# Expert results added into two planes by the scatter itself, in place of four stored groups

### What is the reference?

```python
    logits = h @ wg
    topv, topi = jax.lax.top_k(logits, TOP_K)          # TOP_K = 4 of 16 experts
    gate = jax.nn.softmax(topv, -1)
    weights = jnp.zeros_like(logits).at[bidx, sidx, topi].set(gate)
    a = jax.nn.silu(jnp.einsum('bsd,edh->bseh', h, w1)) * jnp.einsum('bsd,edh->bseh', h, w3)
    y = jnp.einsum('bseh,ehd->bsed', a, w2)
    moe = jnp.einsum('bsed,bse->bsd', y, weights)
    return x + moe
```

### What was edited?

There are now two tensors `y_store` of 1024 rows each (and 128 rows for empty slots). The first is preset with `x`, the second with zeros, by three stores on the sync queue behind the store of `h_store`. The scatter adds to what stands in HBM; even tiles go to the first tensor, odd tiles to the second. Scatter i waits until scatter i-2, which goes to the same tensor, has landed, and the first one waits for the preset stores. All four results of a token carry the same row number, which makes the calculation of the indices one operation shorter. At the end each quarter is two loads of 256 KB and one addition of the two planes, in place of two loads of 512 KB and four additions.

```diff
-YROWS = TOKENS * TOP_K + 1 + TILES * P
-PAIR_AT = (TOKENS * 2 + 1, 0)
+YROWS = TOKENS + P
...
-        def load_pair(eng, b, pair):
+        def load_sums(eng, b):
 
             at = slice(b * TB * D, (b + 1) * TB * D)
-            rows = y_store[PAIR_AT[pair]:PAIR_AT[pair] + 2 * TOKENS, :].rearrange("(j p t) d -> p j (t d)", j=2, p=P)
-            eng.dma_start(y_back[:, 2 * pair:2 * pair + 2, at], rows[:, :, at]).then_inc(*pair_landed(b, pair)[:2])
+            for i in range(2):
+                rows = y_store[i][0:TOKENS, :].rearrange("(p t) d -> p (t d)", p=P)
+                eng.dma_start(y_back[:, i, at], rows[:, at]).then_inc(fetched[1 + b], 16)
...
             sp.dma_start(h_store.rearrange("(p t) c -> p t c", p=P), hrow.bitcast(F32)).then_inc(h_stored, 16)
+            sp.wait_ge(total_ready, 1)
+            sp.dma_start(y_store[0][0:TOKENS, :].rearrange("(p t) d -> p t d", p=P), x[:, :, :]).then_inc(stored, 16)
+            sp.wait_ge(trash_made, 2)
+            sp.dma_start(y_store[0][TOKENS:, :], xn[:, 0, :]).then_inc(stored, 16)
+            sp.dma_start(y_store[1].rearrange("(n p) d -> p n d", p=P),
+                         xn[:, 0:1, :].broadcast_to([P, T + 1, D])).then_inc(stored, 16)
             for i in range(YBUF):
                 sp.wait_ge(y_sent[i], 16 * len(range(i, TILES, YBUF)))
-            for b in range(B):
-                load_pair(sp, b, 0)
+            for b in range(0, B, 2):
+                load_sums(sp, b)
...
+            pool.wait_ge(total_ready, 1)
+            nc.gpsimd.memset(xn[:, 0, :], 0.0).then_inc(trash_made, 1)
...
             def send(i):
+                if i == 0:
+                    pool.wait_ge(stored, 48)
+                if i >= 2:
+                    pool.wait_ge(y_sent[(i - 2) % YBUF], 16 * ((i - 2) // YBUF + 1))
                 pool.wait_ge(y_ready, i + 1)
-                nc.gpsimd.indirect_dma_start(y_store, bass.IndirectOffsetOnAxis(index[:, i:i + 1], 0),
-                                             y[:, i % YBUF, :], None).then_inc(y_sent[i % YBUF], 16)
+                nc.gpsimd.indirect_dma_start(y_store[i % 2], bass.IndirectOffsetOnAxis(index[:, i:i + 1], 0),
+                                             y[:, i % YBUF, :], None, compute_op=ALU.add)\
+                    .then_inc(y_sent[i % YBUF], 16)
...
-            nc.vector.tensor_scalar(signed, found, 0.0, -1.0, ALU.is_gt, ALU.mult)
             link(nc.vector.scalar_tensor_tensor(empty, found, 0.0, trash_ids, ALU.is_equal, ALU.mult))
-            link(nc.vector.tensor_tensor(source, signed, found, ALU.add))
-            link(nc.vector.tensor_scalar(source, source, TOKENS - 1, None, ALU.bitwise_and))
-            nc.vector.scalar_tensor_tensor(index, empty, 2.0 * TOKENS, found, ALU.add, ALU.add).then_inc(index_ready, 1)
+            nc.vector.tensor_scalar(source, found, -1.0, 0.0, ALU.add, ALU.max)
+            nc.vector.scalar_tensor_tensor(index, empty, -1.0, found, ALU.add, ALU.add).then_inc(index_ready, 1)
...
-                for pair in range(2):
-                    vec.wait_ge(*pair_landed(b, pair)[::2])
-                    for j in (2 * pair, 2 * pair + 1):
-                        last = nc.vector.tensor_tensor(x_flat[:, at], x_flat[:, at], y_back[:, j, at], ALU.add)
-                        if j < TOP_K - 1:
-                            link(last)
+                vec.wait_ge(fetched[1 + b], homes_of(1 + b) + 32)
+                last = nc.vector.tensor_tensor(x_flat[:, at], y_back[:, 0, at], y_back[:, 1, at], ALU.add)
                 last.then_inc(total_ready, 1)
```

More of the change, by code:

```diff
@@ L319, in build @@
         trash_ids = c6([TILES], I32)
-        signed = c6([TILES], F32)
         index = c6([TILES], I32)
@@ L336, in build @@
         picked = c6([NE], F32)
-        y_back = carver(0, TOP_K * T * D)([TOP_K, T * D], F32)
+        y_back = carver(0, 2 * T * D)([2, T * D], F32)
         ps = top.enter_context(nc.psum_tensor("ps", [P, 8, 512], F32))[:, :, :]
@@ L483, in build @@
         h_store = nc.dram_tensor("h_store", (TOKENS, HROW // 2), F32, kind="Internal").ap()
-        y_store = nc.dram_tensor("y_store", (YROWS, D), F32, kind="Internal").ap()
+        y_store = [nc.dram_tensor(f"y_store{i}", (YROWS, D), F32, kind="Internal").ap() for i in range(2)]
         block = top.enter_context(nc.Block())
@@ L703, in _ @@
                 ts = slice(b * TB, (b + 1) * TB)
-                sp.wait_ge(total_ready, b + 1)
+                sp.wait_ge(total_ready, b + 2)
                 sp.dma_start(outs[:, ts, :], x[:, ts, :]).then_inc(stored, 16)
-            sp.wait_ge(stored, 16 * B)
+            sp.wait_ge(stored, 16 * (B + 3))
         CONSTS = 12 * 16
@@ L886, in _ @@
             pool.wait_ge(src_ready, 10)
-            nc.gpsimd.iota(trash_ids, pattern=[[P, TILES]], base=2 * TOKENS + 1, channel_multiplier=1)\
+            nc.gpsimd.iota(trash_ids, pattern=[[0, TILES]], base=TOKENS + 1, channel_multiplier=1)\
                 .then_inc(trash_made, 1)
@@ L1164, in _ @@
                 act.wait_ge(y_sent[i], 16 * len(range(i, TILES, YBUF)))
-            for b in range(B):
-                load_pair(act, b, 1)
+            for b in range(1, B, 2):
+                load_sums(act, b)
         @block.vector
@@ L1655, in _ @@
             rms_scale(6)
-            nc.vector.tensor_tensor(x[:, T - TB:T, :], x[:, T - TB:T, :], xn[:, T - TB:T, :], ALU.add)
+            nc.vector.tensor_tensor(x[:, T - TB:T, :], x[:, T - TB:T, :], xn[:, T - TB:T, :], ALU.add)\
+                .then_inc(total_ready, 1)
             split_lo(4, ff_ln_w)
@@ L2310, in inputs_for @@
     token = T * p[:, None, None] + np.arange(T)[None, :, None]
-    route[:, 337:369] = (token + np.array((1, 1 + TOKENS, -TOKENS, -2 * TOKENS))).reshape(P, T * TOP_K)
+    route[:, 337:369] = np.repeat(token + 1, TOP_K, axis=2).reshape(P, T * TOP_K)
     route[:, 97:113] = 1 + P * np.arange(NE)
```

### What does the profiler show before the change?

The page is one execution under the profiler, slowest core; times in us unless marked ns, Lnnn a source line. Parts: engine busy times, 40 slices in busy tenths (PEclk is TensorE's granted clock), DMA queues, the critical chain, the costliest instruction groups (busy, mean ns, idle before and its releaser), DMA issues.

```text
span 771.3 us, 16440 instructions
## 1 busy us (share of the span) xinstructions
PE 615.5 (80%) x5410; PEld 424.7 (55%) x5410; DVE 565.0 (73%) x1914; ACT 439.4 (57%) x1221; POOL 486.6 (63%) x517
## 2 busy tenths in 40 slices
PE   0237997469788778788799889999998789999970
PEld 0114575246566554466577667677785346666640
DVE  5999659877877998877388668778875855555545
ACT  4923533049678753666567665776782237766640
POOL 1050556239989895498678869877743247777750
PEclk9778998799999988999899999999999989999995
DMA  9500040125555262023512422241242713333427
GB/s 305 203 1 1 10 140 16 55 82 165 165 164 164 83 206 83 1 56 56 96 22 49 93 46 42 43 83 28 55 166 100 328 58 99 107 107 106 105 86 272
DMA packets 80394, 78.04 MB, mean 101 GB/s; under 512 B 49280, under 2 KB 70528, under 8 KB 79680
## 3 DMA queue, kind: packets, MB, share of 16 engines
q1 hardware_dynamic: 74720, 62.30, 27.7%
q0 software_dynamic: 4512, 12.71, 5.7%
q10 hardware_dynamic: 1088, 2.10, 0.8%
HBM read 47.53 MB, written 18.55 MB: 86 GB/s over the span
## 4 chain that ended last, share of the span: by engine, by line
PE 41%; DVE 23%; POOL 14%; ACT 9%; issue 8%; DMA 3%; SPq 0%; ACTq 0%; DVEq 0%; POOLq 0%
PE ps L2235 8%; PE ps L1913 6%; ACT arena L1097 4%; PE ps L2135 4%; PE ps L2258 4%; POOL arena L863 3%; PE ps L2118 3%; PE ps L2151 3%; POOL arena L857 2%; PE ps L1970 2%; PE ps L1878 2%; DVE arena L1497 2%; POOL arena L798 1%; ACT arena L1005 1%; PE ps L1856 1%
## 5 line engine op out<-in xcount | busy, mean ns | idle before, releaser
L863 POOL TENSOR_TENSOR arena<-arena,tiny 128x512 f32<-128x512 f32 x64 | 95.3, 1489 | 57.7 <-DVE tiny L1608 57.5
L1097 ACT ACTIVATE arena<-arena,tiny 128x128 f32<-128x128 f32 (+1 forms) x256 | 112.5, 442 | 0.5
L1596 DVE CUSTOM_DVE_ANT_0 arena<-ps,causal 128x128 f32<-128x128 f32 (+1 forms) x256 | 75.9, 353 | 14.6 <-issue 14.6
L2235 PE MATMUL ps<-arena 128*128 (+1 forms) x282 | 68.7, 380 | 0.9 <-DVE arena L1751 0.5
L898 POOL DMA_INDIRECT arena<-h_store,arena x47 | 46.0, 979 | 33.4 <-DVE arena L1730 19.4
L1913 PE MATMUL ps<-arena,xt_hi 128*128 128x512 f16 x192 | 58.0, 384 | 8.8 <-ACT arena L1057 6.5
L2135 PE MATMUL ps<-arena 128*64 128x128 f32 x768 | 56.1, 280 | 10.4 <-DVE arena L1612 5.7
L1604 DVE COPY arena<-ps 128x512 f32<-128x512 f32 x64 | 44.2, 691 | 26.8 <-PE ps L2118 24.2
L1744 DVE SCALAR_TENSOR_TENSOR ps<-ps,arena 128x256 f32<-128x256 f32 x47 | 20.3, 433 | 55.6 <-ACT arena L1155 55.6
L904 POOL DMA_INDIRECT y_store<-arena x47 | 46.4, 988 | 20.2 <-issue 11.6
L1005 ACT ACTIVATE arena<-arena 128x256 f32<-128x256 f32 x128 | 54.6, 506 | 2.6 <-DVE arena L1497 2.4
(11 more groups left out here) (308 smaller groups left out, 1737.2 us busy)
## 6 DMA issues: line engine op xcount, KB each, us to landing
e_store<-arena SPq DMA_DIRECT2D x13, 768.0 KB, 4.2
arena<-e_store SPq DMA_DIRECT2D x13, 768.0 KB, 9.0
work<-w_dram SPq DMA_DIRECT2D x27, 256.0 KB, 4.7
xn<-w_dram SPq DMA_DIRECT2D x21, 256.0 KB, 4.6
arena<-w_gate_up_t_dram SPq DMA_DIRECT2D x2, 1024.0 KB, 9.2
arena<-wq_dram SPq DMA_DIRECT2D x2, 1024.0 KB, 7.7
arena<-wo_dram SPq DMA_DIRECT2D x2, 1024.0 KB, 5.5
arena<-y_store SPq DMA_DIRECT2D x4, 512.0 KB, 8.9
```

Source lines behind the costliest of these rows:

```text
L863: nc.gpsimd.tensor_tensor(p, p, arec[:, u % 4, :].unsqueeze(2).broadcast_to([P, GH, L]), ALU.mult)\
L1097: nc.scalar.activation(p, p, ACT.Exp, bias=anm[:, u % 4, h:h + 1], scale=-1.0, accum_out=asum[:, u % 4, h:h + 1]).then_inc(a_exp, 1)
L1596: last = nc.vector.tensor_tensor_reduce(ap_[u % 4][:, h, 0:L], head_scores(u, h), causal[:, S - L:S], 1.0, 3.4e38, ALU.add, ALU.min, anm[: ...
L2235: last = mm(ps[:, 2 + i % 2, :], xg[:, i % 2, x_half * KB + k, :], weights(hidden_weights(slot, w_half, k), i), start=(n == 0), stop=(n == 5))
```

### How fast was the old version?

| | us |
|---|---|
| time, median of 3 runs | 773.43 (772.62 to 774.69) |
| time of the profiled execution | 773.34 |
| its span | 771.3 |
| TensorE busy | 615.5 (80%) |
| VectorE busy | 565.0 (73%) |
| GpSimd busy | 486.6 (63%) |
| ScalarE busy | 439.4 (57%) |

### Did it help?

The kernel now needs 2.5% more time.

| | before | after |
|---|---|---|
| time, median of 4 runs, us | 774.06 (772.62 to 777.94) | 793.6 (792.3 to 794.5) |
| time after / time before | | 1.0253 (95% interval 1.0219 to 1.0287) |
| span of the profiled execution, us | 771.3 | 792.6 |
| GpSimd busy, us | 486.6 | 515.6 |
| first scatter issued at, us | 636.5 | 636.9 |

The kernel is slower by 2.5%. The table splits the 21.3 us of the spans: 0.4 before the first scatter, 26.2 between the first and the last (139.3 in place of 113.1), and 5.4 given back behind the last.

A forecast was written before the change was run, and what follows sets the result against it. GpSimd was taken to set the pace in the last 150 us; 773.4 - 9 (end) + 2 (scatter waits at the end) + 1 (second wait) - 0.3 (routing) gave about 767 us, range 760 to 778.

The forecast's parts named there:

- the price of issuing the adding scatter: On GpSimd in each tile: the sum had no longer issue, keeping the plain scatter's 0.99 us.
- the way to the slower side: Tiles: adding issue 0.3 us longer or landing over 5.5 us; 12 us or more, end near 779; chance slower 0.24.
- GpSimd sets the pace at the tiles: In the last 150 us: GpSimd issues a gather and a scatter per tile, 2.57 us from scatter to scatter.
- reading and writing the target: At each adding scatter: read and write together land in about 4 us, against 2.4 us for a plain scatter.
- the chain of waits on the scatter two before: Between scatters 5.14 us apart: holds with about 1 us to spare; costs about 2 us at the end.
- The shorter end: After the last tile: half the bytes loaded back, end near 762.3 in the 771.3 us span, 9 us less.
- the landing of the last quarter: At the end: last quarter lands near 759, loads issued at 752.1; then one addition (0.7) and store (2.5).
- The second wait instruction on GpSimd: At each tile's scatter: may cost some 0.03 us a tile, 1 us in all.
- The three stores that preset the two planes: After the store of the gathered rows, over 10 us ahead of the first scatter: should hide.
- the shorter routing: In the routing: one operation less gives back 0.3 us.

### Why was the prediction wrong?

The forecast was 767 us, and 793.6 us were measured. The main cause: issuing an adding scatter occupies GpSimd for 1.59 us instead of 0.99, and with that GpSimd paces the tiles. Its round for a tile is one gather, one scatter and two gaps of 0.30 us; with a gather of 0.98 us it takes 3.18 us instead of 2.57, in 39 rounds. With the adding form put into the kernel before and nothing else of the change, the kernel took 798.0 us against 772.1; with plain scatters in the changed kernel it took 765.7.

- The step that failed is the price of issuing the adding scatter: the sum had it at that of a plain one, and it is 0.60 us more. Over 39 rounds of gather and scatter, each 0.61 us longer, this is 24 us, and it turned the gain into a loss. No row of the kernel before had a price for the adding form, and the sum took the cheapest value for it, that of a plain scatter, without a reason. The longer issue was named as the way to the slower side, but at half its size: "0.3 us longer" and 779 us.
- That GpSimd sets the pace at the tiles, so that each tenth of a microsecond on a scatter's issue counts some forty times, was right for what a longer issue costs: with the adding form alone in the kernel before, 0.61 us a round became 24.4 us between the first scatter and the last. It was only half the picture of the kernel before, whose chain of waits ran over TensorE's matmuls at 2.40 and later about 2.5 us a tile, with GpSimd as full beside it at 2.57 us. So a shorter issue is worth less: plain scatters of half the rows in the changed kernel cut the round to 2.49 us, and the tiles got 1.3 us shorter (111.8 us from the first scatter to the last for 113.1), not 39 x 0.08 = 3.1, as TensorE then set the pace.
- That reading and writing the target would let a scatter land in about 4 us and that the chain of waits on the scatter two before would hold was right within the tiles: 3.8 us, and no such wait shows from 640 to 760 us. But the landing is counted from the start of the issue, and 0.6 of the 1.4 us that it grew are the longer issue, which the forecast did not have; that the figure came out near 4 us is in part luck. With plain scatters the same waits kept the 113.0 us between first and last scatter. At the end of the changed kernel they cost 1.8 us (139.3 us from first to last scatter, for 137.5 in the kernel before with adding scatters and no such waits) and the last landing 1.1 us more (3.5 us from the last issue, for 2.4); together about 3, where 2 was forecast.
- The shorter end, with half the bytes loaded back and four additions in place of sixteen, was forecast to save 9 us and saved 6.5 from the loads' issue to the end of the span (12.7 for 19.2). The mis-sized term is the landing of the last quarter: 7 us after the first load's issue was the estimate, 8.65 was measured for half the bytes. The rest is that the last two quarters land together, so that two additions (1.29 us together) and then the store follow, 4.0 us where 3.2 were put.
- The second wait instruction on GpSimd, put at 0.03 us a tile, costs nothing that shows within the tiles: the gap stays at 0.30 us. Only the first scatter is issued later behind the results that it waits for, 0.81 us for 0.29, which makes most of the term for the start below; the cause was not looked into. The three stores that preset the two planes hide, as forecast: they are issued by 610.8 us and land in under 10, and the first scatter comes at 636.9 (636.5 before). Of the 0.3 us for the shorter routing 0.07 show (first gather at 623.78 for 623.85).
- The sum as measured, from the profiled executions: 771.3 + 0.4 (start) + 24.4 (the longer issue) + 1.8 (waits for landings at the end) + 1.1 (last landing) - 6.5 (end) = 792.5; the span is 792.6.

The Trainium skill, page "DMA: Bandwidth & Descriptors", section "SWDGE vs HWDGE vs iDMA", says that for DMAs issued from GpSimd a core of GpSimd computes the descriptors in software, and that a packet preferably holds up to 4096 bytes. The runs agree with the first: with half the bytes in as many rows the issue stayed at 1.59 us, with half the rows it fell to 1.43. The scatters here kept within the second and used it differently: the plain one had 32 packets for its 128 KB, 4 KB each, and the adding one had a packet for each row, of 1 KB or of 512 bytes.

Of the 0.60 us between the forms, a small part goes with the rows: for 128 and 64 rows the adding issue took 1.59 and 1.43 us, the plain one 0.99 and 0.91, and a line through each pair leaves 0.44 us apart at no rows. What GpSimd does in these 0.44 us stays open. No run looked into it.

### What carries over to other kernels?

In this kernel an indirect DMA was work of GpSimd before it was work of the DMA engines: 0.99 us to issue a plain scatter, 1.59 us for an adding one. Where GpSimd paces a loop, first ask what the new form of an instruction costs to issue, and price it from a run before it goes into each round; a saving at the end is had once, the issue is paid in every tile. The change saved 6.5 us behind the loop, and the adding scatters cost 24 us in it. By this account they would fit where GpSimd has time to spare in each round, or where far fewer scatters are issued; no run here tested that.

### What did the runs show of the hardware?

- Issuing an indirect scatter of 128 rows of 1 KB from SBUF to HBM took GpSimd 0.99 us plain and 1.59 us adding; of 64 rows, 0.91 and 1.43 us; adding 128 rows of 512 bytes took 1.59 us as well. The first adding scatter took 1.64 us to issue while the DMA engines had no packet of the software queue to move.
- In each tile the software queue had 96 packets with plain scatters (4512 for 47 tiles) and 80 with plain scatters of half the rows (3760), hence 32 per plain scatter and 64 per gather, if half the rows are half the packets; with adding scatters it had 192 (9024) and with adding scatters of half the rows 128 (6016), hence 128 and 64 per adding scatter, one for each row.
- The addition lengthened the median landing of a scatter from 2.4 to 3.8 us, and to 3.3 us with half the bytes in as many rows, counted from the start of the issue; 0.6 us of each increase is the longer issue.
- Two loads a quarter of 256 KB each, 2 MB in all, took 8.65 us from the first issue until the last two of the four additions could start.
